# First group of a selective scan cut to one chunk; the image turned and y preset on VectorE inside the scan's block

**Profiler page.** The page is one execution under the profiler, slowest core; times in us unless marked ns, Lnnn a source line. Parts: engine busy times, 40 slices in busy tenths (PEclk is TensorE's granted clock), DMA queues, the critical chain, the costliest instruction groups (busy, mean ns, idle before and its releaser), DMA issues. The chain is left out here.

```text
span 2426.6 us, 31211 instructions
## 1 busy us (share of the span) xinstructions
PE 2086.6 (86%) x8844; PEld 1227.7 (51%) x8844; DVE 1996.5 (82%) x5164; ACT 1727.6 (71%) x2341; POOL 1445.1 (60%) x1324
## 2 busy tenths in 40 slices
PE   6578988989888888989889898898898895799996
PEld 3234544544444444445445444444454552499982
DVE  7379999998998999999999989999994597733337
ACT  2288888888888888888888888888992542233346
POOL 3566986876877877879868868778776000000001
PEclk9779999999999999999989999999999997799996
DMA  2331221221211211212212212112112100103011
GB/s 70 130 72 38 49 57 25 57 57 25 61 42 38 61 44 38 59 37 50 57 22 60 57 25 60 42 39 51 34 23 54 30 0 2 37 1 81 1 46 34
DMA packets 221584, 107.16 MB, mean 44 GB/s; under 512 B 187733, under 2 KB 217485, under 8 KB 219978
## 3 DMA queue, kind: packets, MB, share of 16 engines
q1 hardware_dynamic: 221138, 104.52, 17.5%
q0 software_dynamic: 112, 0.53, 0.1%
q10 hardware_dynamic: 168, 0.12, 0.0%
HBM read 74.90 MB, written 30.21 MB: 43 GB/s over the span
## 5 line engine op out<-in xcount | busy, mean ns | idle before, releaser
L517 PE MATMUL n_ps_s<-s_u,s_tri 128*128 128x384 f32 (+1 forms) x2240 | 989.7, 530 | 152.8 <-DVE s_u L819 150.6
L819 DVE SCALAR_TENSOR_TENSOR s_u<-s_phi,n_bc,n_ps_s 128x192 f32<-128x192 f32 x2336 | 846.8, 401 | 91.3 <-PE n_ps_s L517 91.3
L809 DVE SCALAR_TENSOR_TENSOR s_u<-s_u,n_bc,n_ps_x 127x192 f32<-127x192 f32 x2336 | 847.5, 401 | 10.7 <-ACT s_u L605 4.8
L711 POOL TENSOR_TENSOR n_half<-s_u 127x384 f32<-127x384 f32 x584 | 581.1, 1001 | 260.4 <-DVE s_u L819 246.9
L588 ACT ACTIVATE s_phi<-n_ps_z 128x512 f32<-128x512 f32 x876 | 508.8, 595 | 153.5 <-PE n_ps_z L480 151.7
L517 PEld LDWEIGHTS n_ps_s<-s_u,s_tri 128*128 128x128 f32 (+1 forms) x2240 | 354.2, 196 | 397.6 <-issue 212.7
L600 ACT ACTIVATE s_u<-s_phi,s_eps 127x1024 f32<-127x1024 f32 x438 | 501.5, 1145 | 0.0
L605 ACT ACTIVATE s_u<-s_u 127x1024 f32<-127x1024 f32 x438 | 447.0, 1057 | 0.0
L480 PE MATMUL n_ps_z<-n_ad,n_z 96*128 96x256 bf16 (+3 forms) x1848 | 355.9, 288 | 35.6 <-ACT s_phi L588 17.8
L480 PEld LDWEIGHTS n_ps_z<-n_ad,n_z 96*128 96x128 bf16 (+3 forms) x1848 | 172.4, 102 | 369.0 <-issue 188.0
L715 POOL TENSOR_TENSOR n_half<-n_half 127x384 f32<-127x384 f32 x292 | 316.3, 1083 | 22.9
(11 more groups left out here) (206 smaller groups left out, 2377.8 us busy)
## 6 DMA issues: line engine op xcount, KB each, us to landing
n_z<-zc_scratch SPq DMA_DIRECT2D x876, 47.6 KB, 2.5
zc_scratch<-n_parts SPq DMA_DIRECT2D x54, 381.0 KB, 3.1
n_xg<-xi_scratch SPq DMA_DIRECT2D x14, 762.0 KB, 4.5
s_tw<-in_tw SPq DMA_DIRECT2D x8, 648.0 KB, 5.0
xi_scratch<-s_phi SPq DMA_DIRECT2D x3, 1152.0 KB, 4.2
xi_scratch<-s_u SPq DMA_DIRECT2D x3, 1152.0 KB, 8.2
p_ti<-in_ti SPq DMA_DIRECT2D x8, 432.0 KB, 3.9
s_low<-in_x SPq DMA_DIRECT2D x2, 864.0 KB, 8.7
```

Source lines behind the costliest of these rows:

```text
L517: nc.tensor.matmul(ps_s[0:ROWS + 1, i % 3, 0:2 * E], tri[0:n, :], xs[0:n, j % B, p * 2 * E:(p + 1) * 2 * E], start=True, stop=True).then_i ...
L711: p_.tensor_tensor(half[:, min(i, 1), :], x[:, 0:2 * E], x[:, 2 * E:4 * E], ALU.add).then_inc(halved, 1)
L809: ins = v_.scalar_tensor_tensor(by_gd(xs[0:ROWS, j % B, n * E:(n + 1) * E]), by_state(gs[0:ROWS, j % 2, :], n), scalar(j, ROWS, 0, n), by_ ...
L819: ins = v_.scalar_tensor_tensor(by_gd(xs[0:ROWS + 1, j % B, n * E:(n + 1) * E]), by_state(phi[0:ROWS + 1, j % PR, :], n), scalar(j, ROWS + ...
```

**Old kernel.**

- median of 3 runs: 2430.09 us (2429.61 to 2430.39)
- profiled execution, its own time: 2428.44 us
- its span: 2426.6 us
- granted TensorE clock, mean: 0.933
- busy PE / DVE / ACT / POOL: 86% / 82% / 71% / 60%

**Task.**

```python
xi = silu(conv2d(xi, conv_w, conv_b, groups=E, pad=1))        # E = 192 channels, L = 2304 pixels
xf = xi.reshape(Bs, E, L)
xt = swapaxes(xi, 2, 3).reshape(Bs, E, L)                     # the image turned
xs = stack([xf, xf[..., ::-1], xt, xt[..., ::-1]], axis=1)    # K = 4 directions
dlt, b, c = split(einsum('bkcl,krc->bkrl', xs, x_proj_w))
dlt = softplus(einsum('bkrl,kdr->bkdl', dlt, dt_proj_w) + dt_proj_b)
phi = exp(-cumsum(dlt[..., None] * A_log, axis=3))
h = phi * cumsum(dlt[..., None] * b * xs[..., None] / (phi + 1e-12), axis=3)
y = einsum('bkdln,bknl->bkdl', h, c) + Ds
ys = y1 + y2 + y3 + y4                                        # turned and reversed back, then summed
...
```

**Change tried.** The first group holds one chunk, the 18 others four each (before: 18 groups of four and a last one of one chunk). The first group's preparation is placed as if its steps began at -6, so the loop begins at index -18. The three copies that turn the image move from GpSimd in the front to VectorE at the start of the scan's block, with their stores on SyncE there; the three copies that set y to the sum of D move from GpSimd to VectorE, after the first group's running sum. The loads of z for steps 0 and 1 are issued just ahead of the stores of the second group's parts.

```diff
-NG = -(-NCH // GCH)
+FIRST = 1
+NG = 1 + -(-(NCH - FIRST) // GCH)
...
-            for i, t in enumerate((0, 1, 2)):
-                sp.wait_ge(turned, i + 1)
-                sp.dma_start(s.xi_dram[1, :, SLOT[t], :], s.xi_turned[:, SLOT[t], :]).then_inc(s.turned_stored, 16)
...
-            turn = lambda t: s.xi_turned[:, SLOT[t], :].rearrange("p (w h) -> p h w", h=H)
-            for t, n in ((0, 1), (1, 5), (2, 2 + NPIECE)):
-                pool.wait_ge(xi_done, n)
-                p_.tensor_copy(turn(t), rows(s.xi[:, SLOT[t], :])).then_inc(turned, 1)
...
-        first = [B * GCH * g for g in range(NG)]
-        held = [min(GCH, NCH - GCH * g) * ROWS for g in range(NG)]
-        runs_of = [runs(g * GW, g * GW + held[g]) for g in range(NG)]
+        starts = [0] + list(range(FIRST, NCH, GCH)) + [NCH]
+        first = [B * c for c in starts[:-1]]
+        held = [(starts[g + 1] - starts[g]) * ROWS for g in range(NG)]
+        runs_of = [runs(starts[g] * ROWS, starts[g + 1] * ROWS) for g in range(NG)]
...
-        group_at = {j: g for j, g in zip(first, range(NG))}
-        group_of = lambda j: j // (B * GCH)
+        group_at = {j: g for j, g in zip([first[1] - B * GCH] + first[1:], range(NG))}
         chunk_of = lambda j: j // B
+        group_of = lambda j: (chunk_of(j) - FIRST) // GCH + 1
+        place_of = lambda j: chunk_of(j) - starts[group_of(j)]
...
-        FROM, UNTIL = -12, STEPS + 1
         DBC_LEAD, DT_LEAD, CUM_LEAD, PART_LEAD, BC_LEAD = 12, 11, 10, 9, 7
+        FROM, UNTIL = min(group_at) - DBC_LEAD, STEPS + 1
...
             load_xi(1)
+            for t in range(TILES):
+                sp.wait_ge(turned, t + 1)
+                sp.dma_start(s.xi_dram[1, :, t, :], s.xi_turned[:, t, :]).then_inc(s.turned_stored, 16)
             for s_ in range(FROM, UNTIL):
-                if real(s_ + 4):
+                if s_ + 4 >= first[1] and real(s_ + 4):
                     load_z(s_ + 4)
                 if (g := due(s_, PART_LEAD - 2)) is not None:
+                    if g == 1:
+                        for j in range(first[1]):
+                            load_z(j)
                     store_parts(g)
                 if (g := due(s_, DBC_LEAD + 4)) is not None and g > 1:
                     load_xi(g)
...
                 if q == 0 and j == 0:
                     act.wait_ge(s.xi_stored, 16 * TILES)
+                    act.wait_ge(turned, TILES)
                     act.wait_ge(dtx_done, 1)
...
             def add_y(ci):
                 pool.wait_ge(y_copied, ci + 1)
-                pool.wait_ge(set_up, 4 + TILES)
+                pool.wait_ge(y_set, TILES)
...
                 if (g := due(s_, PART_LEAD - 1)) is not None:
                     split_rest(g)
-                    if g == 0:
-                        for t in range(TILES):
-                            p_.tensor_copy(s.ysum[:, t, :], s.dsum[:, ecol(t):ecol(t) + 1].broadcast_to([EM, L])
-                                           ).then_inc(set_up, 1)
...
+            for t in range(TILES):
+                v_.tensor_copy(s.xi_turned[:, t, :].rearrange("p (w h) -> p h w", h=H), rows(s.xi[:, t, :])
+                               ).then_inc(turned, 1)
             for s_ in range(FROM, UNTIL):
                 g = due(s_, CUM_LEAD)
...
                     if g is not None and p == 7:
                         keep_sums(g)
+                if g == 0:
+                    for t in range(TILES):
+                        v_.tensor_copy(s.ysum[:, t, :], s.dsum[:, ecol(t):ecol(t) + 1].broadcast_to([EM, L])
+                                       ).then_inc(y_set, 1)
```

More of the change, by code:

```diff
@@ L152, in front @@
         ident_in, diag_done, pe_conv_done = sem("f_ident_in"), sem("f_diag_done"), sem("f_pe_conv_done")
-        conv_done, xi_done, turned = sem("f_conv_done"), sem("f_xi_done"), sem("f_turned")
+        conv_done, xi_done = sem("f_conv_done"), sem("f_xi_done")
         small_done = sem("f_small_done")
@@ L350, in scan @@
         z_in = [sem(f"n_z_in{i}") for i in range(ZR)]
-        border_in = s.border_in
+        border_in, turned, y_set = s.border_in, sem("n_turned"), sem("n_y_set")
         block = ctx.enter_context(nc.Block())
-        first = [B * GCH * g for g in range(NG)]
-        held = [min(GCH, NCH - GCH * g) * ROWS for g in range(NG)]
-        runs_of = [runs(g * GW, g * GW + held[g]) for g in range(NG)]
-        gaps_of = [gaps(g * GW, g * GW + held[g]) for g in range(NG)]
+        starts = [0] + list(range(FIRST, NCH, GCH)) + [NCH]
+        first = [B * c for c in starts[:-1]]
+        held = [(starts[g + 1] - starts[g]) * ROWS for g in range(NG)]
+        runs_of = [runs(starts[g] * ROWS, starts[g + 1] * ROWS) for g in range(NG)]
+        gaps_of = [gaps(starts[g] * ROWS, starts[g + 1] * ROWS) for g in range(NG)]
         xg_loads = [16 * sum(len(r) for r in runs_of[1:g + 1]) for g in range(NG)]
         last_chunk = [(BEGIN[k] + L - 1) // ROWS for k in range(K)]
-        group_at = {j: g for j, g in zip(first, range(NG))}
-        group_of = lambda j: j // (B * GCH)
+        group_at = {j: g for j, g in zip([first[1] - B * GCH] + first[1:], range(NG))}
         chunk_of = lambda j: j // B
+        group_of = lambda j: (chunk_of(j) - FIRST) // GCH + 1
+        place_of = lambda j: chunk_of(j) - starts[group_of(j)]
         borders = last_chunk[:-1]
@@ L439, in load_z @@
                 g, b = group_of(j), j % B
-                lo = chunk_of(j) % GCH * ROWS
+                lo = place_of(j) * ROWS
                 sp.wait_ge(zc_out, 48 * (g + 1))
@@ L457, in _ @@
                     if s_ == B * c + 10:
-                        sp.wait_ge(dt_mm, TILES * (c // GCH + 1))
+                        sp.wait_ge(dt_mm, TILES * (group_of(B * c) + 1))
                         sp.dma_start(s.wdt[:, i % 2, :, :], d["wdt"][:, i + 2]).then_inc(wdt_in[i % 2], 16)
@@ L520, in turn_x @@
             def turn_x(j):
-                g, c0 = group_of(j), chunk_of(j) % GCH * ROWS
+                g, c0 = group_of(j), place_of(j) * ROWS
                 pe.wait_ge(dtx_done, g + 1)
@@ L796, in scalar @@
                 col = j % B * 2 * N + ty * N + n
-                return bc[0:n_rows, group_of(j) % 2, chunk_of(j) % GCH, col:col + 1]
+                return bc[0:n_rows, group_of(j) % 2, place_of(j), col:col + 1]
             def drive(j, p):
```

**Estimate beforehand.** The loop was taken as near VectorE's limit (busy 203.66 of 220 us), so an earlier start should come through: 13 us gained, less 2.7 and 3.8 given back, net 6.5 us faster, 2423.5 us, range 2415 to 2430.

**Effect.** Run time stayed within half a per cent, up by 0.16%.

The changed kernel takes 2433.1 us (median of 19 runs, 2430.89 to 2436.08), the kernel before 2428.46 us (19 runs, 2425.67 to 2432.78) beside it: ratio 1.0016, 95% interval 1.0009 to 1.0022. It is slower by about 4 us, where 6.5 us of gain were forecast.

The account below looks back on a forecast made before the run.

Parts of the forecast that it names:

- a start 13 us earlier: Start of the scan: first decay at 99.3 + 9.5 + 5.6 = 114.4 us instead of 127.35, 13 us earlier.
- The block begins 6.6 us earlier: Start of the scan's block: without the wait for GpSimd's turn of two tiles it begins near 85.2 us, 6.6 earlier.
- 14 us from the block's start to the second group's softplus: Front of the scan: one chunk instead of four, VectorE's three turns 12 us at most; 14 instead of 26.8 us, softplus at 99.3.
- That rival: Start and loop: VectorE's turn and GpSimd's spread slow each other, start gains 6 us, full groups stall 10: 2434 us; slower 0.10.
- 9.5 us for softplus and product, 5.6 us for z: Before the first decay: second group's softplus and product with x take 9.5 us, then z, loaded behind group 2's x, 5.6.
- Three chunks more in the loop, 2.7 us: Loop: three chunks of preparation move in, costing VectorE 3/4 of 3.61 us, 2.7 us given back.
- Group 2 (the third group) in the ramp, before the loop runs full, the collision with the spread and the larger last group, 3.8 us together: Loop: group 2's preparation between steps 1 and 2, GpSimd's split meeting the spread in step 10, four-chunk last group: 3.8 us lost.

**Why the prediction was wrong.**

The forecast was 2423.5 us, faster by 6.5: a start 13 us earlier, of which 6.5 us are given back in the loop. Measured were 8.1 us of gain at the first decay (ScalarE's first exp of the steps) and 11.4 us given back from there to the end of the steps, which end 3.3 us late: start and give-back are each off by 4.9 us. The step that turned the gain into a loss is the price of the new grouping, put at 6.5 us: 2.7 for three chunks more in the loop, and 3.8 for group 2's preparation among the first steps, a collision on GpSimd and a larger last group.

The main cause of the outcome is the new grouping, which moved the passes with which GpSimd splits a group's running sums directly ahead of two spreads of A (GpSimd's pass of 5.36 us that fills the matrix of decay rates for the next direction). VectorE then waited for GpSimd's sums of the states in two steps of the loop, which lost 4.1 and 5.3 us, together 9.4. With only those two spreads put three steps later the kernel took 2424.1 us instead of 2433.1, below the 2429.8 of the kernel before beside it. Without the grouping, with the six copies moved alone, it took 2424.3 us; with the grouping alone 2438.6.

Point by point:

- **The block begins 6.6 us earlier.** Right, and too small: it began 10.4 us earlier. GpSimd's turn of the first tile had also slowed VectorE's convolution beside it: the second tile's eight taps took 24.80 us before and 21.20 without it.
- **14 us from the block's start to the second group's softplus.** Mis-sized: 20.7 us (81.5 to 102.2). The turned copies took 2.1 us each on VectorE, not the 4.0 that I took over from GpSimd, but VectorE and GpSimd held each other up: the first copy lasted 7.5 us, until 2.2 us after the spread had ended at 86.8, a memset of GpSimd lasted 6.28 us instead of 0.52, and the four passes that split one chunk took 5.9 us beside VectorE's copies that set y, but 2.8 with those copies on GpSimd. That rival was named, with a start that gains only 6 us.
- **9.5 us for softplus and product, 5.6 us for z.** 8.3 and 8.7 us. That SyncE loads group 2's x before the first z was seen, but not the second cost of it: behind that load, the loads of z took 8.2 us to the first decay (111.11 to 119.28). With the loads of z first they took 5.8 (104.71 to 110.47), and the kernel 2425.1 us.
- **Three chunks more in the loop, 2.7 us.** This step failed. I priced them by VectorE's running sums alone. A full group costs the loop 10.2 us, a group of one chunk 3.5, so three chunks cost 6.7: 2.5 are the running sums, and 4.0 are VectorE's longer wait for TensorE (5.2 us against 1.2), which this term left out. TensorE's queue stands there behind ScalarE's softplus and two table loads, and its granted clock is 0.50; which of the two costs how much stays open.
- **Group 2 (the third group) in the ramp, before the loop runs full, the collision with the spread and the larger last group, 3.8 us together.** All three were named, but the collision in one place only (the spread in step 10; the one in step 82 was missed), and none had a price of its own. This was the decisive mis-sizing. Group 2's preparation took 2.1 us between first decay and step 0 (18.7 us instead of 16.6, with the grouping alone too, and not with the copies alone) and 6.2 us in step 0; the collisions took 9.4; the one-chunk group, no longer there, gave 3.5 back, and smaller differences of single steps 2.8, 1.4 us of them in step 50, where in the kernel before a group's split, two steps after a spread, held VectorE up for 1.3 us. 2.1 + 6.2 + 9.4 - 3.5 - 2.8 = 11.4 us; this holds the three chunks too, so it stands against the whole 6.5.

The way to the other side that the forecast named, a start gaining 6 us and full groups stalling VectorE by 10 for 2434 us, came out nearly in its numbers (step 0 began 6.0 us earlier), but in part by luck: 9.4 of the 11.4 us given back came from GpSimd's spreads and not from full groups. With 0.10 the loss had too small a chance: its parts were visible in the order of the program, and I did not count the steps on which GpSimd's passes would meet. How much of the 4.6 us between the medians lies behind the steps stays open: the traces differ by up to 2.9 us there with the same code. The later spreads and the earlier loads of z were not tried together.

**What to carry to other kernels.**

Shifting a software pipeline's groups by a few steps shifts every occasional job against every other one: list, for each engine, the steps on which occasional jobs fall, and see that no two long ones follow each other where another engine's buffers wait for the work between. Price work that moves into a steady loop by what a group costs there as a whole (the loop's step with it less the step without), not by its time on the busiest engine. And a queue that waits in program order, such as the one that issues loads, should not have a load that waits for late work ahead of the load that starts the pipeline.

**What the runs showed of the hardware.**

A turning copy of 128x2304 f32 took 2.1 us on VectorE undisturbed and 4.0 us on GpSimd. Beside each other the two engines did not share but waited: VectorE's copy, issued at 81.49, ended at 88.99, 2.2 us after GpSimd's spread had ended (81.47 + 5.35 = 86.82); GpSimd's memset of 32x512, 0.52 us when VectorE is idle, was held from 87.07 to 93.35, until all three copies were done (92.88), and was not let in between them. Beside the copies that set y the same trace shows them taking turns: a cast of GpSimd, 0.50 us with those copies on GpSimd itself, was issued at 96.07 and ended at 97.62, 0.36 us after VectorE's first copy (97.26); the second copy (97.18 to 98.84) ended 1.22 us after that cast, and GpSimd's next pass 0.76 us after that copy. What made the memset wait for all three copies stays open.

The Trainium skill says in "SBUF — State Buffer", section "Who interferes with whom", that VectorE in a two-port mode and GpSimd contend for one pair of ports, that whoever issues first has it for the whole instruction and that the other fully blocks. This trace agrees with that for the spread and the first copy and for the copies that set y; it differs for the memset, which was issued before the second and the third copy (88.84 and 90.78) and still ran behind both. In which mode the copies ran, no run here shows.

The same pair cost in the other direction before the change: eight taps of the convolution with both inputs in SBUF took 3.6 us more while GpSimd turned a tile (24.80 against 21.20), and that tile's turn took 5.94 us against 4.0 for the others.
